# Another order of the prologue, and all shift copies issued by SP, in a two-layer attention kernel

## What was changed

SP issues every shift copy: phases 0 and 1 singly, phases 2 and 3 already as a double copy; ScalarE issues none. On DVE the positions and the queries with v come before the statistics of batch 0. On TensorE the three fill matmuls are gone, the raw phases stand between the transposes, and both values are made before the loop. On ScalarE the load of the table for Exp comes after the prologue's evictions. In the loop the transpose for layer 1 (`turn1`) comes after the last product with values of its step.

```diff
-SINGLES = AHEAD - 1
-BY_SP = 5
+SINGLES = 2
...
-                for r in range(rows):
+                for r in range(SPAN):
                     shift_rows(sp, k, pairs, r)
...
             for k in range(SINGLES):
-                shift_pairs(k, 1, BY_SP)
+                shift_pairs(k, 1)
+            for k in range(SINGLES, AHEAD - 1, 2):
+                shift_pairs(k, 2)
...
                 if k % 2 == 0 and k + AHEAD < PHASES:
-                    shift_pairs(k + AHEAD - 1, 2, SPAN)
+                    shift_pairs(k + AHEAD - 1, 2)
...
             def raw_pair_out(k):
                 raw_out(2 * k)
                 raw_out(2 * k + 1)
-                if k < SINGLES:
-
-                    act.wait_ge(S["raw_out"], 2 * (k + 1))
-                    act.wait_ge(S["ends_out"], k + 1)
-                    for r in range(BY_SP, SPAN):
-                        shift_rows(act, k, 1, r)
...
+            raw_pair_out(0)
             deviations(1)
-            raw_pair_out(0)
+            raw_pair_out(1)
+            raw_pair_out(2)
+            raw_pair_out(3)
+            k_out(0, 0)
+            v_out(0)
+            raw_pair_out(4)
+            v_out(1)
 
             act.activation(table_try[:, :], eps_col[:, :], ACT.Exp)
-            raw_pair_out(1)
-            k_out(0, 0)
-            for k in range(2, AHEAD):
-                raw_pair_out(k)
             for k in range(PHASES + 1):
                 if k + AHEAD < PHASES:
                     raw_pair_out(k + AHEAD)
-                if k == 0:
-                    v_out(0)
-                    v_out(1)
...
+            rp_out(0)
+            qv_out(0)
             spreads(0)
-            rp_out(0)
             inverse(0)
-            qv_out(0)
+            ends_out(0)
             spreads(1)
             inverse(1)
-            ends_out(0)
             qv_out(1)
+            ends_out(1)
+            xT_out(0)
             rp_out(1)
-            xT_out(0)
+            ends_out(2)
             xT_out(1)
-            ends_out(1)
             qu_out(0)
-            ends_out(2)
             ends_out(3)
...
             make_qv(0)
             make_qv(1)
-            fill(FILLS[0], WARM)
...
             raw_phase(0)
             make_rp(1)
+            raw_phase(1)
             pe.wait_ge(S["qv_out"], PAIR)
             turn_x(0)
+            raw_phase(2)
             pe.wait_ge(S["qv_out"], 2 * PAIR)
             turn_x(1)
-            raw_phase(1)
 
             pe.wait_ge(S["rp_out"], 2)
             make_qu(0)
+            raw_phase(3)
             make_k(0, 0)
-            for k in range(2, AHEAD):
-                raw_phase(k)
+
+            pe.wait_ge(S["qu_out"], PAIR)
+            make_v(0)
+            raw_phase(4)
+
+            pe.wait_ge(S["k_out"], 1)
+            make_v(1)
             for k in range(PHASES + 1):
                 if k < PHASES:
                     scores_and_raws(k)
                 if k == 0:
-                    make_v(0)
                     pe.wait_ge(S["ends_out"], AHEAD + 1)
                     make_qu(1)
-                    make_v(1)
...
-                if k == STEP_TURN1:
-
-                    pe.wait_ge(S["raw_out"], BLOCKS)
-                    turn1(0)
...
                 if k in VALUES_LAST:
                     values(STEP_VALUES.index(k))
+                if k == STEP_TURN1:
+
+                    pe.wait_ge(S["raw_out"], BLOCKS)
+                    turn1(0)
```

More of the change, by code:

```diff
@@ L289, in raw_room, with shift_rows @@
             return raw_sb[:, u % RAW_RING, :]
-        def shift_rows(queue, k, pairs, r):
+        def shift_rows(sp, k, pairs, r):
             at, to, skip = 2 * k % RAW_RING, 2 * k % BD_RING, SPAN - 1 - r
@@ L295, in shift_rows @@
             source, target = (a[r::SPAN, i:i + 2 * pairs, :].rearrange("p u n -> p (u n)") for a, i in ((raw_sb, at), (bd, to)))
-            queue.dma_start(target[:, 0:run], source[:, skip:skip + run]).then_inc(window_in[k % RINGS], 16)
+            sp.dma_start(target[:, 0:run], source[:, skip:skip + run]).then_inc(window_in[k % RINGS], 16)
         @block.sync
@@ L310, in _, with shift_pairs @@
             load_x(3)
-            def shift_pairs(k, pairs, rows):
+            def shift_pairs(k, pairs):
                 sp.wait_ge(S["raw_out"], 2 * (k + pairs))
```

## The computation

```python
def _rel_shift(x):
    B, H, Lq, Lr = x.shape
    xp = jnp.concatenate([jnp.zeros((B, H, Lq, 1), x.dtype), x], axis=-1)
    xp = xp.reshape(B, H, Lr + 1, Lq)
    return xp[:, :, 1:].reshape(B, H, Lq, Lr)[..., Lr - Lq:]
...
B, Lq, D = w.shape                      # 4, 512, 128; 16 heads of 8
r = _sin_rpe(Lq, D, w.dtype)
q, k, v = (w @ Wq.T, w @ Wk.T, w @ Wv.T)   # split into heads
rp = (r @ Wr.T)                            # split into heads
AC = jnp.einsum('bhid,bhjd->bhij', q + u_bias, k)
BD = jnp.einsum('bhid,hjd->bhij', q + v_bias, rp)
BD = _rel_shift(BD)
attn = jax.nn.softmax((AC + BD) * scale, axis=-1)
out = jnp.einsum('bhij,bhjd->bhid', attn, v)
```

## Where the time went without the edit

| what | before |
|---|---|
| time, median of 3 runs | 120.7 us (120.64 to 121.94) |
| the profiled execution: its own time, its span | 120.67 us, 118.8 us |
| TensorE busy | 102.6 us, 86% of the span |
| DVE, ScalarE, GpSimd busy | 58.7, 57.4, 47.5 us |
| chain that ended last | TensorE 57%, DVE 13%, ScalarE 9%, DMA 7%, ScalarE's queue of issues 5% |
| granted clock of TensorE, 13 to 24 us, 30 to 36 us, 36 to 102 us | 1.00, 0.65, 1.00 |
| phase 0 in the loop: first relative scores of phase 5 | 29.93 us |
| eight double copies on SP, issued in a row from 48.67 us | 5.69 us |
| from issue of a copy to its landing | 1.8 to 3.6 us, median 2.7 |

### Profiler output for the unedited kernel

The page is one execution under the profiler, slowest core; times in us unless marked ns, Lnnn a source line. Parts: engine busy times, 40 slices in busy tenths (PEclk is TensorE's granted clock), DMA queues, the critical chain, the costliest instruction groups (busy, mean ns, idle before and its releaser), DMA issues.

```text
span 118.8 us, 3735 instructions; the slowest of 8 cores (117.7 to 118.8 us)
## 1 busy us (share of the span) xinstructions
PE 102.6 (86%) x1481; PEld 61.1 (51%) x1481; DVE 58.7 (49%) x218; ACT 57.4 (48%) x132; POOL 47.5 (40%) x80
## 2 busy tenths in 40 slices
PE   6999889426999998998999999999959989989860
PEld 2344333202574566855456785386445647566640
DVE  0055883040464174453637262546734275819963
ACT  4012335533335687693667684542433746543730
POOL 8223891028073994412404440444331342075200
PEclk9999999955579999999999999999999999986999
DMA  2899222444137238766785862580000000000001
GB/s 42 205 300 281 83 102 88 171 135 178 48 86 218 59 92 220 190 161 191 236 215 124 264 181 50 134 223 8 0 0 0 6 0 0 0 3 6 0 0 44
DMA packets 6564, 12.90 MB, mean 109 GB/s; under 512 B 1553, under 2 KB 4241, under 8 KB 5778
## 3 DMA queue, kind: packets, MB, share of 16 engines
q1 hardware_dynamic: 5874, 11.42, 33.9%
q10 hardware_dynamic: 672, 1.24, 3.3%
HBM read 4.04 MB, written 0.13 MB: 35 GB/s over the span
## 4 chain that ended last, share of the span: by engine, by line
PE 57%; DVE 13%; ACT 9%; DMA 7%; ACTq 5%; issue 5%; POOL 1%; SPq 1%; DVEq 0%
PE ps L1149 11%; PE ps L1091 10%; DMA x<-x_all 7%; PE ps L1163 7%; PE ps L1127 5%; ACTq L296 5%; PE ps L1050 5%; PE ps L1100 4%; ACT raw_sb L523 4%; PE ps L1056 4%; PE ps L1200 2%; ACT gated L606 2%; PE ps L1212 2%; DVE stats L701 1%; DVE xn L969 1%
## 5 line engine op out<-in xcount | busy, mean ns | idle before, releaser
L430 POOL TENSOR_SCALAR s_sb<-s_sb,s_max 128x512 f32<-128x512 f32 x32 | 21.9, 694 | 39.5 <-DVE s_max L792 39.5
L792 DVE CUSTOM_DVE_ANT_0 s_sb<-ps,bd 128x512 f32<-128x512 f32 x32 | 20.8, 689 | 10.9 <-PE ps L1127 10.9
L1091 PE MATMUL ps<-rp,qv 32*32 32x512 f32 x256 | 19.3, 659 | 5.7 <-ACT raw_sb L523 5.2
L523 ACT ACTIVATE raw_sb<-ps 128x512 f32<-128x512 f32 x32 | 17.3, 593 | 10.6 <-PE ps L1091 7.9
L542 ACT ACTIVATE prob<-ps 128x512 f32<-128x512 f32 x32 | 17.4, 595 | 9.3 <-PE ps L1149 9.1
L1149 PE MATMUL ps<-wa,s_sb 128*128 128x128 f32 x128 | 17.4, 277 | 1.6 <-DVE raw_sb L742 0.9
L742 DVE COPY raw_sb<-ps 128x16 f32<-128x16 f32 x16 | 2.8, 174 | 31.6 <-PE ps L1100 31.6
L1127 PE MATMUL ps<-keys,qu 32*32 32x512 f32 x256 | 18.3, 628 | 0.0
L1149 PEld LDWEIGHTS ps<-wa,s_sb 128*128 128x128 f32 x128 | 14.0, 141 | 6.0 <-issue 2.9
L1100 PEld LDWEIGHTS ps<-rp,qv 32*32 32x32 f32 x256 | 7.0, 112 | 10.5 <-issue 7.0
L1163 PE MATMUL ps<-prob,v_ext 128*32 128x128 f32 x256 | 8.5, 275 | 1.0 <-ACT prob L542 0.7
(11 more groups left out here) (147 smaller groups left out, 142.6 us busy)
## 6 DMA issues: line engine op xcount, KB each, us to landing
bd<-raw_sb SPq DMA_DIRECT2D x48, 129.5 KB, 2.8
bd<-raw_sb SPq DMA_DIRECT2D x20, 64.5 KB, 1.9
wb<-pack_b SPq DMA_DIRECT2D x4, 263.5 KB, 3.8
x<-x_all SPq DMA_DIRECT2D x4, 256.0 KB, 8.7
bd<-raw_sb ACTq DMA_DIRECT2D x12, 64.5 KB, 2.0
wi<-w_int SPq DMA_DIRECT2D x1, 576.0 KB, 8.4
wave<-waves ACTq DMA_DIRECT2D x1, 288.0 KB, 5.4
wa<-pack_a SPq DMA_DIRECT2D x1, 276.0 KB, 6.8
```

What stands on the lines that cost most here:

```text
L430: pool.tensor_scalar(s_sb[:, u % S_RING, :], s_sb[:, u % S_RING, :], -1.0, s_max[:, u % (2 * S_RING):u % (2 * S_RING) + 1], ALU.mult, ALU. ...
L523: act.activation(raw_room(u)[:, 0:L], B(RAW[u % 2]), ACT.Copy).then_inc(S["raw_out"], 1)
L792: dve.tensor_tensor_reduce(s_sb[:, u % S_RING, :], B(SCORE[u % 2]), bd_room(u), -1.0, BIG, ALU.add, ALU.min, s_max[:, u % (2 * S_RING):u % ...
L1091: ins = pe.matmul(B(RAW[u % 2])[rows_of(strip), :], qv[at, slot, columns_of(t, half, strip)], rp[at, slot, w:w + L], start=True, stop=True)
```

## A guess before measuring

From 13 to 36 us ScalarE's evictions and copy issues, not TensorE, were taken as the limit; afterwards mostly TensorE. 120.7 - 6.1 (earlier phase 1) - 0.6 (turn) is 114.0, plus 0.6 for gaps: 114.6 us, range 111.8 to 117.6.

## Timing with the edit

Change in run time: -6.6%.

The changed kernel takes 113.07 us (112.81 to 113.43, 4 runs) against 120.9 us before (four runs, one more than in the table above): a ratio of 0.934, 95% interval 0.9275 to 0.9404. The profiled execution's span is 111.0 us instead of 118.8.

What follows compares the result with a forecast made beforehand.

Steps and rivals of the forecast that it cites:

- main mechanism: From 13 to 36 us TensorE waits for ScalarE, which evicts relative scores and issues shift copies; phase 1 then starts earlier.
- the 0.6 us added for unseen gaps: Whole kernel: 0.6 us added to the summed 114.0 us for gaps the forecast did not see.
- the clock: TensorE, granted half its clock from 24 to 30 us before, was expected to keep it up; no size given.
- Seven microseconds of issues on ScalarE: After the first four pairs, 12 shift copies at median 596 ns, about 7 us, during which the next pair cannot be evicted.
- The start of phase 1: Start of steady work in the loop: near 29.8 us instead of 35.93, 6.1 us earlier, moving nearly everything behind it.
- The five relative phases made ahead, both transposes, keys and values: Prologue without ScalarE issues: all fit until about 26 us, against 29.9 us for phase 0 before with values still to come.
- The load of the table for Exp: On ScalarE, now behind the values: the 1.28 us load delays the eviction of phase 5 and costs about 1.6 us.
- First relative scores: Prologue: queries with v end near 11.7 us instead of 12.9, so first raw scores start 1.2 us earlier.
- The copies were to land barely in time: SP's second group, double copies at 0.71 us per issue, lands near 32 us, needed at 34: hidden, barely.
- The route by which the change could have been slower: SP issues near 1.1 us each, phase 4 finds its copies 3 us later: 123 us; slower given 0.05.
- The turn behind the product of values: In the loop, the turn at 87.42 us that waited for DVE lets the product go ahead: some 0.6 us less.

## Looking back

### Why the prediction was right, and where its sizes were off

The forecast was 114.6 us (111.8 to 117.6), faster with a chance of 0.91; measured were 113.07 us. Direction, range and main mechanism held. Phase 1 of the loop started 1.0 us earlier than forecast, and the 0.6 us added for unseen gaps were not needed; together these are about the 1.5 us between forecast and time. One step, the clock, came true without having been argued or priced.

**The main cause.** Between the first relative scores and phase 1 of the loop TensorE no longer waits so long that its clock falls, and there is less to wait for: on the slowest cores this stretch shrank from 22.83 to 16.60 us, which is 6.23 of the 7.8 us that the span lost. Filling TensorE's waits in the old kernel with idle matmuls kept the granted clock at 1.00 instead of 0.50 and shortened the stretch by 1.91 us. At a held clock, taking the issues off ScalarE shortened it by a further 2.89 us (20.92 to 18.03), and the new order by another 1.43 us (18.03 to 16.60). In another sequence the shares come out somewhat differently: between the medians of the cores the issues are worth 2.6 to 3.0 us and the order 1.0 to 1.4 us.

**Neither half does it alone.** With the copies moved to SP and the old order kept, the kernel took 118.79 us, 2.2 us less than before; with the new order and ScalarE still issuing, 118.48 us, 2.5 us less. Together they gave 7.8 us. Each half left waits at which the clock fell to half (with SP issuing, on all eight cores, at waits of 1.1 to 1.3 us; with the new order on six of eight, on the slowest behind a wait of 1.71 us), and the bodies of a raw phase, 1.09 us at the full clock, then took 1.96. The prediction said in one sentence that the clock would stay up and gave neither a reason nor a price. It was right, but nothing in it told why both halves were needed for that; this step was lucky.

**Seven microseconds of issues on ScalarE.** The prediction named 12 issues of 596 ns as time in which no pair could be evicted, and the old chain had 5.8 us of them. Taking them away is worth 2.6 to 3.0 us at a held clock, so here the share of the chain overstated the gain by about a factor of two. A likely reason, not isolated by a run, is that the evictions, matmuls and transposes between the issues have to be done in order anyway.

**The start of phase 1, forecast near 29.8 us and 6.1 us earlier than before.** It started at 28.79 us, 7.1 us earlier. This is the main term that was mis-sized. The five relative phases made ahead, both transposes, keys and values were forecast to be done at about 26 us and were done at 25.55; that is 0.45 us. The load of the table for Exp behind them was well sized: with its trial instruction it holds the next eviction from 26.26 to 27.76 us, 1.5 us against 1.6 foretold. The rest of the way from the values to phase 1, for which the forecast has 2.2 us and no working, took 1.74 us.

**First relative scores, forecast 1.2 us earlier.** Between the slowest cores they were 0.84 us earlier (13.03 to 12.19 us), between the medians of the cores 0.7 us (12.3 to 11.6). On the slowest core the queries with v ended at 12.04 us and not near 11.7. The chain there now runs through the landing of the weights at 8.20 us instead of that of the first batch. No run isolates this step.

**The copies were to land barely in time.** The last copy of the second group, phases 2 and 3, was issued by SP from 29.44 us and landed 3.3 us later, near 32.8 us, against 32 foretold; the addition of phase 2 began at 34.84 us, right behind DVE's own work, so the copies were hidden with about 2 us to spare. The route by which the change could have been slower, SP issuing at 1.1 us a copy, did not come: SP's median stayed at 574 ns, though single issues took up to 1.45 us.

**The turn behind the product of values, forecast to save 0.6 us.** With the turn put back ahead of the product, and nothing else changed, the step lengthened from 5.21 to 5.86 us. The chain of that run shows why: the turn waits for DVE's normalisation, and the product of values stood behind it.

The Trainium skill says in "Trainium Kernel Development and Optimization", section Key Constraints, that DMAs issued from SP, ScalarE and GpSimd run on the same 16 DMA engines, and that issuing from several at once only saves the sequencer's issue time. The traces agree: with all copies on SP single copies land 1.9 us after their issue (1.9 and 2.0 us before) and double ones 2.9 us (2.8 before), and what counted was whose time the issues took.

### What to carry to other kernels

Before pricing a wait of TensorE, look at the granted clock of the stretches behind it: here two changes gained 2.2 and 2.5 us alone and 7.8 us together, because only both kept the clock. A few idle matmuls in the waits show what the clock costs with little else touched; test a partial change with them before giving it up, and look core by core, as they may not hold the clock everywhere. Issue DMAs on an engine that has nothing else to do, and price it by the stretch, not by the issues' share of the chain.

### What the runs showed of the hardware

With the new order and ScalarE still issuing, two cores of one execution met the same wait of 1.71 us in the same program; one went on at half clock and the other at full, a difference of 2.8 us at phase 1. So near this edge it differed from core to core whether the clock fell, and the slowest core sets the time. With SP issuing all copies in the old order and TensorE's waits filled, one core of eight still fell, and its stretch from the first relative scores to phase 1 took 19.48 us against 18.02 to 18.05 on the others.

The Trainium skill, "TensorE: Matmul & The Clock Gate", section What's actually happening, calls the gate binary, half or full rate. The traces agree: in all eight cores of every kernel measured here the granted clock is at any time 0.50 (1.2 GHz) or 1.00 (2.4 GHz), and values between are means of stretches that hold both. The bodies of a raw phase take 1.96 us at the one and 1.09 us at the other.
